# Graph message kernel: order of the index padding, the index loads and the bias pieces in the first sixteen steps

## The edit

The padding of the last quarter's index tiles moves from step 2 to the start of VectorE's stream. The rest of the indices is loaded after step 5 instead of after step 3, and the rest of the window bases in step 6 instead of 3, for which the first base load brings 16 numbers instead of 8. The conversions and splits of quarters 1 to 3 move from steps 4 to 9 into steps 7 to 13, the two checks from steps 10 and 12 into 14 and 15, and the store of the later relative indices from step 15 to step 104 (`STARTS[1]`). The bias pieces are made before the first source split, on a semaphore of their own, the first start row is made earlier and the matmul that spreads it (`begin_part`) is the first of step 0. ScalarE copies one number right after its first three DMA issues, which places its table load there.

```diff
-    BASES = 8
+    BASES = 16
 # SyncE
-                if isinstance(s, int) and s == 3:
+                if isinstance(s, int) and s == 6:
                     with nc.allow_non_contiguous_dma(reason="383 numbers"):
                         sp.dma_start(base_raw[0:1, BASES:NG - 1], ...
+                if isinstance(s, int) and s == 3:
                     sp.wait_ge(rel_ready, 1)
                     sp.dma_start(rel_dram[0:P, :], rel[:, 0, :]).then_inc(rel_out, 16)
                     sp.wait_ge(rel_out, 16)
-                if isinstance(s, int) and s == 15:
+                if isinstance(s, int) and s == STARTS[1]:
                     sp.wait_ge(rel_ready, GT)
...
-                if isinstance(s, int) and s == 3:
+                if isinstance(s, int) and s == 5:
                     load_rest()
 # TensorE
                 if isinstance(s, int) and s == 0:
+                    pe.wait_ge(start_ready, 1)
+                    pe.wait_ge(ones_set, 1)
+                    begin_part()
                     turn_edges()
                     pe.wait_ge(matrices_in, 16 * 4)
                     first_layer()
                     pe.wait_ge(consts, 2)
-                    begin_part()
                     rank()
...
-                if isinstance(s, int) and s in (5, 7, 9):
-                    turn_src((s - 3) // 2)
-                if isinstance(s, int) and s == 14:
+                if isinstance(s, int) and s in (9, 11, 13):
+                    turn_src((s - 7) // 2)
+                if isinstance(s, int) and s == 15:
                     pe.wait_ge(src_back, GT + 1)
 # ScalarE
-            act.dma_start(b2f[:, :], ...).then_inc(weights_in, 16)
+            act.dma_start(b2f[:, :], ...).then_inc(b2_in, 16)
             act.wait_ge(memset_done, 1)
+            nc.scalar.copy(sq1[:, :], eps[:, :])
...
-                if isinstance(s, int) and s in (4, 6, 8):
-                    t = s // 2 - 1
+                if isinstance(s, int) and s in (8, 10, 12):
+                    t = s // 2 - 3
                     act.wait_ge(src_rest_in, 48)
                     act.wait_ge(minus_ready, 2)
                     float_src(t)
                     make_rel(t)
-                if isinstance(s, int) and s in (5, 7, 9):
-                    t = (s - 3) // 2
+                if isinstance(s, int) and s in (9, 11, 13):
+                    t = (s - 7) // 2
                     src_turned_back(t, 0, min(P, T // J - t * P))
-                if isinstance(s, int) and s == 10:
+                if isinstance(s, int) and s == 14:
                     act.wait_ge(rel_ready, GT)
...
-                if isinstance(s, int) and s == 12:
+                if isinstance(s, int) and s == 15:
 # VectorE, ahead of the steps
+            nc.vector.memset(eps[:, :], 1e-5)
             nc.vector.memset(W1d[:, :], 0.0)
...
+            dve.wait_ge(iotas, 2 + PARTS)
+            nc.vector.tensor_scalar(start_f[0:1, 0, :], start_i[0:1, 0, :], -BIG, None, ALU.add).then_inc(start_ready, 1)
+            nc.vector.memset(src4[:, GT - 1, :], NB * P).then_inc(rest_padded, 1)
             dve.wait_ge(src_in, 16)
...
             nc.vector.tensor_copy(iota_p, iota_n[:, :]).then_inc(iota_kept, 1)
+            nc.vector.memset(dst4[:, GT - 1, :], 0).then_inc(rest_padded, 1)
+            make_bias()
...
             split_src(0)
 # VectorE, in the steps
                     split_first(0, 0, 0, 2)
                     split_second(0, 0, 2)
-                    make_bias()
...
-                if isinstance(s, int) and s == 2:
-                    nc.vector.memset(src4[:, GT - 1, :], NB * P).then_inc(rest_padded, 1)
-                    nc.vector.memset(dst4[:, GT - 1, :], 0).then_inc(rest_padded, 1)
-                if isinstance(s, int) and s == 4:
+                if isinstance(s, int) and s == 7:
                     dve.wait_ge(dst_rest_in, 64)
                     bases(1, GT)
...
-                if isinstance(s, int) and s in (5, 7, 9):
-                    split_src((s - 1) // 2)
+                if isinstance(s, int) and s in (9, 11, 13):
+                    split_src((s - 5) // 2)
```

More of the change, by code:

```diff
@@ L116, in node_sums_kernel @@
         minus_last = sb("minus_last", [P, 1])
+        sq1 = sb("sq1", [P, 1])
         eps = sb("eps", [P, 1])
@@ L230, in node_sums_kernel @@
         iota_kept = sem("iota_kept")
+        b2_in = sem("b2_in")
+        ones_set = sem("ones_set")
+        start_ready = sem("start_ready")
         coef_kept = sem("coef_kept")
@@ L783, in _ @@
         def _(act):
-            act.dma_start(b2f[:, :], b2.rearrange("(a f) -> a f", a=1).to_broadcast([3, D])).then_inc(weights_in, 16)
+            act.dma_start(b2f[:, :], b2.rearrange("(a f) -> a f", a=1).to_broadcast([3, D])).then_inc(b2_in, 16)
             act.dma_start(b1c[0:D, :], b1.rearrange("(p a) -> p a", a=1)).then_inc(weights_in, 16)
@@ L826, in step @@
                 if isinstance(s, int) and s == 1:
-                    act.wait_ge(weights_in, 16 * 4)
+                    act.wait_ge(weights_in, 16 * 3)
                     keep_x()
@@ L835, in step @@
                 if isinstance(s, int) and s == 0:
-                    act.wait_ge(weights_in, 16 * 4)
-                if isinstance(s, int) and s == EARLY:
+                    act.wait_ge(weights_in, 16 * 3)
+                if isinstance(s, int) and s == 15:
                     act.wait_ge(low_ready, GT + 1)
@@ L945, in link, with make_bias @@
                 dve.wait_ge(dve_step, at[0])
+            def make_bias():
+                nc.vector.memset(minus_last[:, :], -(P - 1.0))
+                dve.wait_ge(b2_in, 16)
+                link(nc.vector.tensor_copy(b2h[:, :], b2f[:, :]))
+                link(nc.vector.tensor_scalar(b2s[:, :], b2h[:, :], ident[0:3, 0:1], None, ALU.mult))
+                for k in (1, 2):
+                    link(nc.vector.tensor_tensor(b2f[:, :], b2f[:, :], b2h[:, :], ALU.subtract))
+                    link(nc.vector.tensor_copy(b2h[:, :], b2f[:, :]))
+                    link(nc.vector.tensor_scalar(b2r[:, :], b2h[:, :], ident[0:3, k:k + 1], None, ALU.mult))
+                    link(nc.vector.tensor_tensor(b2s[:, :], b2s[:, :], b2r[:, :], ALU.add))
+                nc.vector.tensor_copy(b2p[:, :].rearrange("p (j f) -> p j f", j=J),
+                                      b2s[:, :].rearrange("p (a f) -> p a f", a=1).to_broadcast([3, J, D])).then_inc(b2_ready, 1)
+            nc.vector.memset(eps[:, :], 1e-5)
             nc.vector.memset(W1d[:, :], 0.0)
@@ L953, in _ @@
             nc.vector.memset(ones_b[:, :], 1.0)
-            nc.vector.memset(ones_f[:, :], 1.0)
+            nc.vector.memset(ones_f[:, :], 1.0).then_inc(ones_set, 1)
+            dve.wait_ge(iotas, 2 + PARTS)
+            nc.vector.tensor_scalar(start_f[0:1, 0, :], start_i[0:1, 0, :], -BIG, None, ALU.add).then_inc(start_ready, 1)
+            nc.vector.memset(src4[:, GT - 1, :], NB * P).then_inc(rest_padded, 1)
             dve.wait_ge(src_in, 16)
@@ L961, in _ @@
             nc.vector.scalar_tensor_tensor(out=count_own[:, :], in0=ident[:, :], scalar=BIG, in1=earlier[:, :], op0=ALU.mult, op1=ALU.add)
-            dve.wait_ge(iotas, 2 + PARTS)
-            for c in range(PARTS):
+            for c in range(1, PARTS):
                 nc.vector.tensor_scalar(start_f[0:1, c, :], start_i[0:1, c, :], -BIG, None, ALU.add)
@@ L1006, in split_second @@
                 nc.vector.tensor_tensor(win_low[:, r:r + n, :], rest[:, r:r + n, :], win_middle[:, r:r + n, :], ALU.subtract).then_inc(win_split, n)
[L1008 to L1020, removed]
             def bases(t0, t1):
@@ L1053, in step @@
                     split_second(0, 0, 2)
-                    make_bias()
                 if isinstance(s, int) and s == 1:
-                    dve.wait_ge(weights_in, 16 * 4)
+                    dve.wait_ge(weights_in, 16 * 3)
                     nc.vector.tensor_copy(coef_p, coef_b[:, :]).then_inc(coef_kept, 1)
@@ L1060, in step @@
                     attend(s, u, h, v)
+                if isinstance(s, int) and s == 15:
+                    dve.wait_ge(low_ready, GT + 1)
                 if isinstance(s, int) and s == EARLY:
-                    dve.wait_ge(low_ready, GT + 1)
                     dve.wait_ge(counted, s)
```

## What the kernel has to compute

```python
hidden_edge_emb = jnp.tanh(edge_emb @ W1 + b1) @ W2 + b2          # 200000 edges x 64
msg = hidden_atom_emb[edge_list[:, 1]] * hidden_edge_emb          # gather by dst (sorted)
attn = jnp.exp(msg @ linear_coef)
dest = edge_list[:, 0]                                            # src (random)
num = jax.ops.segment_sum(msg * attn, dest, num_segments=n)       # 12500 nodes x 64
den = jax.ops.segment_sum(jnp.broadcast_to(attn, msg.shape), dest, num_segments=n)
out = _layernorm(x + jnp.where(den > 0, num / den, num), axis=-1)
```

## Where the time went without the edit

| what | value |
|---|---|
| median of 3 executions | 2156.61 us (2156.12 to 2156.98) |
| the profiled execution | 2154.7 us, its span 2152.6 us |
| PE busy | 1799.2 us (84%) |
| DVE busy | 1392.6 us (65%) |
| ACT busy | 983.6 us (46%) |
| POOL busy | 1560.1 us (72%) |
| POOL busy, 0 to 130 us | 74.93 of 130.00 us |
| POOL busy, 900 to 1300 us | 304.25 of 400.00 us |
| DMA busy share, 30 to 40 us | 0.76 |
| DMA busy share, 50 to 60 us | 0.95 |

### One profiled run, no edit

One profiled execution on the slowest core, in us unless ns is written; L12 is line 12 of the kernel. 1 busy time (PEld: TensorE's weight loads), 2 busy tenths in 40 slices (PEclk: granted clock), 3 DMA queues, 4 the chain that ended last, 5 costly groups with the idle time before them and its releaser, 6 DMA issues.

```text
span 2152.6 us, 55305 instructions
## 1 busy us (share of the span) xinstructions
PE 1799.2 (84%) x15578; PEld 1407.4 (65%) x15578; DVE 1392.6 (65%) x3611; ACT 983.6 (46%) x3873; POOL 1560.1 (72%) x1617
## 2 busy tenths in 40 slices
PE   5878777676798899989879889988987999999395
PEld 3555555454577777777757767777765778777395
DVE  5755545545576766766667667766765777777285
ACT  3654444444444444444444444444444444444066
POOL 3777777777777777777777777777777777777543
PEclk9998889989899989988999999998998999999698
DMA  5543333334544444544444444444444555453264
GB/s 159 139 115 89 91 102 92 95 98 119 151 128 131 126 128 123 134 129 120 120 123 125 131 128 127 126 131 123 126 112 113 140 133 134 134 138 99 63 161 101
DMA packets 288693, 261.31 MB, mean 121 GB/s; under 512 B 124363, under 2 KB 237726, under 8 KB 288618
## 3 DMA queue, kind: packets, MB, share of 16 engines
q1 hardware_dynamic: 221954, 199.20, 35.7%
q0 software_dynamic: 50048, 52.95, 7.6%
q10 hardware_dynamic: 16616, 8.27, 1.6%
HBM read 183.35 MB, written 76.88 MB: 121 GB/s over the span
## 4 chain that ended last, share of the span: by engine, by line
POOL 55%; issue 21%; PE 13%; DMA 5%; ACT 2%; DVE 2%; SPq 1%; POOLq 1%; DVEq 0%; ACTq 0%
POOL scattered_rows L548 55%; PE bank L734 4%; DMA scattered_rows<-rows,slot 4%; PE bank L710 2%; PE bank L649 2%; ACT rows L815 1%; PE bank L659 1%; PE bank L666 1%; PE bank L632 1%; PE bank L640 1%; PE bank L630 1%; PE bank L647 1%; PE bank L616 1%; DMA win<-in_x 0%; PE bank L613 0%
## 5 line engine op out<-in xcount | busy, mean ns | idle before, releaser
L548 POOL DMA_INDIRECT scattered_rows<-rows,slot x1564 | 1516.0, 969 | 508.5 <-issue 461.7
L1072 DVE TENSOR_REDUCE slot<-bank 128x4 uint32<-128x396 f32 x391 | 221.6, 567 | 523.4 <-DMA scattered_rows<-rows,slot 508.0
L832 ACT COPY edT<-bank 128x256 f32<-128x256 f32 x391 | 145.4, 372 | 615.5 <-PE bank L640 614.1
L710 PEld LDWEIGHTS bank<-back_all,index_f 128*128 128x128 f32 x2940 | 382.1, 198 | 48.2 <-issue 34.7
L815 ACT ACTIVATE rows<-rows 128x64 f32<-128x64 f32 x1564 | 411.7, 337 | 0.1
L710 PE MATMUL bank<-back_all,index_f 128*128 128x65 f32 x2940 | 374.1, 276 | 23.0 <-DVE acc L1122 23.0
L824 ACT COPY xg<-bank 128x256 f32<-128x256 f32 x391 | 145.5, 372 | 436.5 <-PE bank L659 425.8
L649 PE MATMUL bank<-W2d,h 128*128 128x128 f32 x1564 | 306.4, 323 | 0.0
L666 PE MATMUL bank<-edT,W1d 128*128 128x256 f32 x782 | 287.1, 451 | 4.3 <-ACT edT L832 4.3
L613 PE MATMUL bank<-hot,drop_own 128*128 128x396 bf16 x391 | 138.4, 354 | 162.3 <-DVE slot L1072 159.5
L649 PEld LDWEIGHTS bank<-W2d,h 128*128 128x128 f32 x1564 | 226.4, 209 | 52.6 <-issue 12.2
(11 more groups left out here) (119 smaller groups left out, 2761.4 us busy)
## 6 DMA issues: line engine op xcount, KB each, us to landing
ed<-in_edge_attr SPq DMA_DIRECT2D x390, 128.0 KB
rel_all<-relative_dst SPq DMA_DIRECT2D x194, 256.0 KB
back_all<-scattered_rows SPq DMA_DIRECT2D x294, 165.0 KB, 3.2
scattered_rows<-rows,slot POOLq DMA_INDIRECT x1564
scattered_rows<-zero SPq DMA_DIRECT2D x33, 396.0 KB, 4.6
index_i<-scattered_rows SPq DMA_DIRECT2D x98, 132.0 KB, 2.2
win<-in_x SPq DMA_DIRECT2D x391, 32.0 KB
scattered_rows<-zero ACTq DMA_DIRECT2D x7, 693.0 KB
```

The source lines that it names most:

```text
L548: nc.gpsimd.indirect_dma_start(out=rows_dram[:, :], out_offset=bass.IndirectOffsetOnAxis(ap=slot[:, v, j:j + 1], axis=0), in_=rows[:, v, j ...
L710: m = pe.matmul(psSums[u % 2][:, 0:ACC], pick0[:, u % PR, k, :], back0[:, u, k, 0:ACC], start=(k == 0), stop=(k == CAP[c] - 1))
L1072: nc.vector.tensor_reduce(slot[:, u, :], psRank[:, 0:J * NBK].rearrange("p (j b) -> p j b", j=J), AX.X, ALU.max).then_inc(slot_ready, 1)
```

## A guess before measuring

The prediction took GpSimd's scatters to bound the kernel, so only its waits for rows could shrink: 2156.6 - 10.8 - 2.2 = 2143.6, plus one microsecond for a new small gap, gave 2144.5 us, range 2141.5 to 2149.

## Measured

About level: a run takes 0.18% less time than it did.

| | median, us | runs | ratio to the kernel before, 95% interval |
|---|---|---|---|
| before | 2156.36 | 16 | |
| after | 2152.81 | 16 | 0.9982 (0.9974 to 0.9989) |

The change made the kernel about 3.5 us faster, where 12 were forecast (2144.5 us, range 2141.5 to 2149). The profiled execution took 2150.51 us, its span is 2148.4 (before 2154.7 and 2152.6).

The account below looks back on a forecast made before the run.

Parts of the forecast that it names:

- What bounds the kernel: Whole kernel: GpSimd's scatters bound it from their first one to the tail, with only 46.8 us waiting for finished rows.
- The old stall: GpSimd's 11.08 us gap before its ninth scatter would fall to the usual 0.3, 10.8 us less.
- The failed step: Windows of steps 6 and 7, behind the index loads: issued near 31 us, landing near 33 to 34, about when VectorE asks.
- by the same spacing: Issue times for the windows of steps 6 and 7 taken from the old queue's index loads, issued 25.43 to 31.75 us.
- The strongest way to the other side: Crowded loads, clears and windows make windows late at steps 6 to 9: 17 us of new gaps, 2161 us; slower 0.02.
- The first scatter: Start of GpSimd's scatters: at about 20 us instead of 22.22, 2.2 us less, with bias pieces made earlier.
- The index work in steps 8 to 15 is only moved: Later index work in steps 8 to 15 costs nothing, covered by the lead over GpSimd.
- the missing term: An allowance of one microsecond for a new small gap, at no named place, raising 2143.6 to 2144.5 us.

## Looking back

### Why the prediction was wrong

**What bounds the kernel: right.** GpSimd's scatters run in one chain, at 0.97 us each and 0.30 us between them; in the whole changed kernel only three of the 1564 gaps are longer than 0.32 us. What the gaps hold above 0.3 us fell by 5.0 us in the profiled execution, and the last scatter started 5.3 us earlier (2020.98 against 2026.26). The tail behind it was 1.1 us longer, so the span was 4.2 us shorter.

**The old stall, forecast to give 10.8 us: right.** GpSimd's 11.08 us of idle time before its ninth scatter came for the most part from an in-order load queue that waited for the padding of the index tiles and then issued the index loads ahead of two node windows. With padding and windows moved ahead the gap there is 0.3 us. With the padding early but the index loads back in their old place it is 2.52 us. The clears of the scatter area had a smaller part: with them moved to later steps in the kernel before, 8.09 us stayed, as issuing the seven index loads took 2.8 us instead of 6.3.

**The failed step: that the windows of steps 6 and 7, now behind the index loads, would be issued near 31 us and land near 33 to 34, "by the same spacing" as before.** The spacing was read in a stretch in which most of the kernel stood still. There only two clears of 693 KB had been issued by ScalarE, because the stall held ScalarE back as well. Once the stall was gone, four clears were issued between 21.06 and 32.37 us, beside 1 MB of index loads. The clears' queue alone took 66.3% of the engines' time from 25 to 40 us, SyncE's issues took 1.0 to 2.2 us each, the second window was issued at 34.83 and landed 7.8 us later, and VectorE waited 10.38 us. GpSimd had rows until 41.8 us, then stood idle. The window came at 42.6, and it took 7.45 us more, until 50.05, for rows to reach GpSimd again: VectorE sums step 4's scores only behind the window split, ScalarE scales step 4's rows only behind the copy of the next step's gathered window rows, which waited for TensorE, and TensorE came back, after 11 us without work, at the lower of its two clocks (granted 0.50 of 2.4 GHz from 40 to 46.5 us; four second-layer matmuls took 1.15 us at 45.32 and 0.64 at 49.64). By these figures, as an estimate, a window that had landed by 34.7 us would have left no gap. So the 33 to 34 us forecast would have done; what was wrong was the landing time, by some 9 us.

**Clears and index loads together on the DMA engines are the main cause of the small gain, and it is shown:** with the clears alone moved from steps 2 to 8 into steps 7 to 13 of the changed kernel, VectorE's 10.38 us wait for the windows of steps 6 and 7 and GpSimd's 8.24 us gap vanished, and the kernel took 2143.55 us instead of 2152.81. The place in the queue was not enough for this stall, since it was the same in that run. Nor were the clears alone: with the index loads issued at 16 to 18 us and the clears in their old steps there was no wait at steps 6 and 7. That kernel took 2149.85 us, as GpSimd had a gap of 2.52 us before its ninth scatter, behind a wait of 2.83 us for the windows of steps 4 and 5, and one of 2.56 us before the scatter at 77.58. Nor was it the load of the 375 single window bases between the two windows: with these loaded earlier the wait was still 9.65 us.

The Trainium skill bears on this twice. "DMA: Bandwidth & Descriptors", section "Issuing engines are not separate DMA queues", says that transfers started by different engines end up on the same 16 DMA engines and interleave; the traces fit that: beside clears on ScalarE's queue, step 7's window on SyncE's was issued at 34.83 and landed 7.8 us later; without them it was issued at 27.86 and was there when VectorE asked at 32.08, at most 4.2 us later. The same page, section "Queues, rings and completion order", says that each DMA engine goes round-robin between its queues, a packet at a time. No run here shows single turns; the busy share of 66.3% against 27.1% between the two queues says only that the clears took more of the engines' time than all of SyncE's loads.

**The strongest way to the other side had the right place and a too small chance.** It named crowding of index loads, clears and windows at steps 6 to 9, with 17 us of new gaps. There was one, of 7.94 us above the usual, from the windows of steps 6 and 7; the later index work made none. Just under half of its 17 us came. The forecast left 0.02 for a slower kernel and 0.05 for one within 0.2%, which is where the time came out.

**The first scatter, forecast at about 20 us, 2.2 us earlier: the way was right, the size too large.** It came at 20.77, 1.45 earlier; two profiled executions of kernels that are the same up to there differ by 0.92, so the 0.75 short of the forecast is within that spread. The longer stretch ahead of the first source split cost 2.16 us (first hot tile at 10.73 against 8.57; the window split 1.33) where about 1.8 were assumed, and the first message came 1.90 us earlier (15.14 against 17.04). In front of the rows, the copy of step 1's edges on ScalarE moved only 1.46 us (16.87 against 18.33). With the bias pieces put back alone, the first scatter was 2.13 us later than in the changed kernel and the time 1.4 us longer, so this part came through the stall.

**The index work in steps 8 to 15 is only moved: right.** After the 17th scatter no gap of GpSimd is over 0.32 us; in the kernel before one of 0.87 us stood at 65.48.

The terms in the profiled executions: 1.45 at the start, 0.15 before the fifth scatter (1.29 to 1.14), 10.78 before the ninth, 0.57 at 65.48, minus 7.94 before the 17th, make 5.0 us, against 5.3 by which the last scatter moved. Forecast were 10.8 + 2.2 - 1.0 = 12.0; the missing term is the new gap, sized 1.0 instead of 7.94.

### What to carry to other kernels

A stretch right behind a stall shows the transfer times of a machine that stands still: engines that issue bulk transfers step by step were stopped as well. When a stall is removed, list what all queues will then issue in the same stretch, add up their bytes, and compare with what the DMA engines move at a share near 1 (here 3.99 MB in the 15 us from 25 to 40); if it is over, expect the stall to move on. That comparison is advice from this one case and was not tested on another. A bulk transfer that is needed only much later (here the clears, wanted before the scatters of step 12) should be issued when the loads of the next steps don't compete with one-time loads; here that was worth 9.3 us.

### What the runs showed of the hardware that was not expected

- Issuing took longer with bulk transfers on the other queue. One issue of an edge or window load by SyncE took 0.34 to 0.48 us between 24 and 32 us with the clears moved to later steps, and 1.0 to 1.9 us between 27 and 37 us with clears beside it and the DMA share near 1. Seven index loads took 2.8 us to issue without clears beside them and 6.3 us with them, in otherwise equal kernels. So a queue ahead of a small urgent load costs more than its quiet issue times. Which part of the path holds the issue back is not shown.
- A window of 32 KB took 7.8 us from the start of its issue to landing when clears of 693 KB ran on the other queue, and 1.9 us at 35.13 in the kernel before, when only SyncE's queue moved data. Long after the index loads, but beside clears, it still took 5.7 us (issued at 54.62 in the changed kernel) and 6.4 us (issued at 51.27 in the kernel before).
